# Projections of q, k and v as three float32r products on halves

## What was changed

The weights and the shifted tokens are kept as two float32r parts each: a high part, which ScalarE writes with a copy, and a low part, which GpSimd writes as the value less the high part. A projection is the sum of three products. The two shifting DMAs for `xs` are gone; ScalarE reads `hT` at the shifted offset. The copies of the next layer's weights are moved from the end of the slot to its middle. The probabilities `pr` have one buffer in place of two, and `csq`, `rstd` and `xg` share the memory of `gl` and `cen`, with other waits.

```diff
@@
-        wqkv_s = sb("wqkv_s", [P, 3 * IN])
+        w_hi = sb("w_hi", [P, 3 * IN], F32R)
+        w_lo = sb("w_lo", [P, 3 * IN], F32R)
...
-        xs = sb("xs", [P, L])
+        xs_hi = sb("xs_hi", [P, L], F32R)
+        xs_lo = sb("xs_lo", [P, L], F32R)
...
-        pr = sb("pr", [P, 2, 2, CH, WIN])
+        pr = sb("pr", [P, 2, CH, WIN])
...
-        csq = sb("csq", [P, GT])
-        rstd = sb("rstd", [P, GT])
         xn = cen
-        xg = sb("xg", [P, GT])
+        xg = cen
         gl = sb("gl", [P, FC, GT])
+        csq = gl[:, 0, :]
+        rstd = gl[:, 1, :]
@@ block.sync
-            def shifted(n, b, half):
...
-                for s in range(2):
-                    lo, off = 64 * s, 1 - s + half * GT
-                    sp.dma_start(xs[lo:lo + 64, half * GT:(half + 1) * GT],
-                                 hT[lo:lo + 64, b, off:off + GT]).then_inc(xs_in, 16)
@@ block.tensor
+            def product(out, j, col):
+
+                tok, cols = slice(j * P, (j + 1) * P), slice(col, col + 512)
+                pe.matmul(out, xs_hi[:, tok], w_hi[:, cols], start=True, stop=False)
+                pe.matmul(out, xs_hi[:, tok], w_lo[:, cols], start=False, stop=False)
+                return pe.matmul(out, xs_lo[:, tok], w_hi[:, cols], start=False, stop=True)
+
             def project_q(n, j):
...
-                    mm = pe.matmul(pa[:, c, :], xs[:, j * P:(j + 1) * P], wqkv_s[:, c * 512:(c + 1) * 512], start=True, stop=True)
+                    mm = product(pa[:, c, :], j, c * 512)
                 mm.then_inc(proj_q, 1)
...
+                    mm = product(pb[:, c, :], j, IN + c * 512)
                 mm.then_inc(proj_k, 1)
...
+                    product(pa[:, c, :], j, 2 * IN + c * 512).then_inc(proj_v, 1)
@@ block.scalar
             def mlp_square(M):
                 act.wait_ge(f_cen, BASE + M + 1)
+                act.wait_ge(f_out, BASE + M)
...
+            def take_x(n, b, half):
+
+                act.wait_ge(f_res, BASE + 2 * n - 6)
+                act.wait_ge(proj_v, BASE + 2 * NB * n - (NB if half == 0 else 0))
+                for s in range(2):
+                    lo, off = 64 * s, 1 - s + half * GT
+                    act.activation(xs_hi[lo:lo + 64, half * GT:(half + 1) * GT], hT[lo:lo + 64, b, off:off + GT],
+                                   ACT.Copy).then_inc(xs_top, 1)
+
             def take_qk(l):
-                act.activation(wqkv_s[:, 0:2 * IN], wqkv_in[:, 0:2 * IN], ACT.Copy).then_inc(w_qk, 1)
+                act.activation(w_hi[:, 0:2 * IN], wqkv_in[:, 0:2 * IN], ACT.Copy).then_inc(w_top_qk, 1)
...
@@ slot of ScalarE
                 if body:
                     keep_v(n, j)
+                if swap is not None and j == 6:
+                    act.wait_ge(w_in, BASE + 16 * LOADS * (swap + 1))
+                    act.wait_ge(proj_k, BASE + G + 2)
+                    take_qk(swap)
+                    act.wait_ge(rot_k, BASE + G + 2)
+                    take_rot(swap)
+                if swap is not None and j == 7:
+                    act.wait_ge(proj_v, BASE + 2 * G + 2)
+                    take_v(swap)
+                if body and j == 0:
+                    take_x(n, b, 1)
+                if body and j == 4 and following is not None:
+                    take_x(n + 1, following, 0)
                 if ahead:
                     roots(na, ja)
...
-                if swap is not None and j == 6:
...
@@ block.vector
                     if s == 0:
-                        dve.wait_ge(p_turned, BASE + 2 * G - 2)
-                    dve.tensor_tensor(pr[:, j % 2, s, :, :], psc[:, s, :].rearrange("p (h k) -> p h k", k=WIN),
+                        dve.wait_ge(p_turned, BASE + 2 * G)
+                    dve.tensor_tensor(pr[:, s, :, :], psc[:, s, :].rearrange("p (h k) -> p h k", k=WIN),
...
-                dve.wait_ge(f_xg, BASE + M)
+                dve.wait_ge(f_a, BASE + FC * M)
@@ block.gpsimd
+            def rest_x(n, b, half):
+                for s in range(2):
+                    lo, off = 64 * s, 1 - s + half * GT
+                    pool.wait_ge(xs_top, BASE + 4 * n + 2 * half + s + 1)
+                    pool.tensor_tensor(xs_lo[lo:lo + 64, half * GT:(half + 1) * GT], hT[lo:lo + 64, b, off:off + GT],
+                                       xs_hi[lo:lo + 64, half * GT:(half + 1) * GT].bitcast(F32),
+                                       ALU.subtract).then_inc(xs_in, 1)
+                    pool.wait_ge(xs_in, BASE + 4 * n + 2 * half + s + 1)
+
+            def rest_qk(l):
+                pool.wait_ge(w_top_qk, BASE + l + 1)
+                pool.tensor_tensor(w_lo[:, 0:2 * IN], wqkv_in[:, 0:2 * IN], w_hi[:, 0:2 * IN].bitcast(F32),
+                                   ALU.subtract).then_inc(w_qk, 1)
...
@@ slot of GpSimd
                 if ahead:
                     add(na, ja, 0)
                     add(na, ja, 1)
-                if swap is not None and j in (2, 4):
-                    tables(swap, j // 2 - 1)
+                if swap is not None and j in (2, 3):
+                    tables(swap, j - 2)
+                if swap is not None and j == 6:
+                    rest_qk(swap)
+                if swap is not None and j == 7:
+                    rest_v(swap)
+                if j == 0:
+                    rest_x(n, b, 1)
+                if j == 4 and following is not None:
+                    rest_x(n + 1, following, 0)
                 if ahead:
                     scale(na, ja, 0)
                     scale(na, ja, 1)
...
@@ start of GpSimd
             pool.wait_ge(pads, BASE + 1)
+            rest_x(0, 0, 0)
+            rest_qk(0)
+            rest_v(0)
             tables(0, 0)
             tables(0, 1)
```

More of the change, by code:

```diff
@@ L729, in deep_layers @@
         tabled = sem("tables_scaled")
-        xs_in = sem("xs_in")
+        xs_top = sem("xs_high_part")
+        xs_in = sem("xs_low_part")
+        w_top_qk = sem("w_qk_high_part")
+        w_top_v = sem("w_v_high_part")
         proj_q = sem("q_projected")
@@ L877, in round_ @@
                             mlp_shift(n - 1, before, 1)
-                        shifted(n, b, 1)
                     if j == 4:
                         mlp_shift(n, b, 0)
-                        if not last:
-                            shifted(n + 1, ahead, 0)
                     if j == 6 and fetch is not None:
@@ L897, in _ @@
             load(0)
-            shifted(0, 0, 0)
             sp.wait_ge(w_mlp, BASE + 1)
@@ L922, in project_q @@
                 if j % 4 == 0:
-                    pe.wait_ge(xs_in, BASE + 64 * n + 32 + 8 * j)
+                    pe.wait_ge(xs_in, BASE + 4 * n + 2 + j // 2)
                 for c in range(2):
-                    mm = pe.matmul(pa[:, c, :], xs[:, j * P:(j + 1) * P], wqkv_s[:, c * 512:(c + 1) * 512], start=True, stop=True)
+                    mm = product(pa[:, c, :], j, c * 512)
                 mm.then_inc(proj_q, 1)
@@ L929, in project_k @@
                 for c in range(2):
-                    mm = pe.matmul(pb[:, c, :], xs[:, j * P:(j + 1) * P], wqkv_s[:, IN + c * 512:IN + (c + 1) * 512],
-                                   start=True, stop=True)
+                    mm = product(pb[:, c, :], j, IN + c * 512)
                 mm.then_inc(proj_k, 1)
@@ L936, in project_v @@
                 for c in range(2):
-                    pe.matmul(pa[:, c, :], xs[:, j * P:(j + 1) * P], wqkv_s[:, 2 * IN + c * 512:2 * IN + (c + 1) * 512],
-                              start=True, stop=True).then_inc(proj_v, 1)
+                    product(pa[:, c, :], j, 2 * IN + c * 512).then_inc(proj_v, 1)
             def turn_qk(n, j, part):
@@ L987, in turn_p @@
                         mm = pe.transpose(ptr[:, s, i * P:(i + 1) * P],
-                                          pr[:, j % 2, s, 2 * i:2 * i + 2, :].rearrange("p a k -> p (a k)"), ident[:, :])
+                                          pr[:, s, 2 * i:2 * i + 2, :].rearrange("p a k -> p (a k)"), ident[:, :])
                     mm.then_inc(p_turned, 1)
@@ L1199, in exps @@
                     act.wait_ge(less, BASE + 2 * G + s + 1)
-                    p = pr[:, j % 2, s, :, :].rearrange("p a k -> p (a k)")
+                    p = pr[:, s, :, :].rearrange("p a k -> p (a k)")
                     act.activation(p, p, ACT.Exp).then_inc(exped, 1)
@@ L1241, in take_v @@
             def take_v(l):
-                act.activation(wqkv_s[:, 2 * IN:3 * IN], wqkv_in[:, 2 * IN:3 * IN], ACT.Copy).then_inc(w_v, 1)
+                act.activation(w_hi[:, 2 * IN:3 * IN], wqkv_in[:, 2 * IN:3 * IN], ACT.Copy).then_inc(w_top_v, 1)
             def take_o(l):
@@ L1250, in take_mlp, with slot @@
                 act.activation(vec[:, :], vec_in[:, :], ACT.Copy).then_inc(w_mlp, 1)
-            def slot(n, j, ahead=True, body=True, behind=True, feed=True, swap=None, fresh=None):
+            def slot(n, j, b, following, ahead=True, body=True, behind=True, feed=True, swap=None, fresh=None):
                 G = n * NB + j
```

(50 more changed lines are left out.)

## What the kernel has to compute

```python
def attn_layer(x, Wqkv, qs, ksc, Wo):
    b, n, _ = x.shape
    qkv = x @ Wqkv                                 # 128 -> 3 x 1024
    q, k, v = jnp.split(qkv, 3, -1)
    q, k, v = (sh(q), sh(k), sh(v))
    q = l2norm(q) * qs
    k = l2norm(k) * ksc
    ...
    q = q * cos * scale + rotate_half(q) * sin * scale
    k = k * cos * inv + rotate_half(k) * sin * inv
    out = local_attention(q, k, v)
    return out.transpose(0, 2, 1, 3).reshape(b, n, INNER) @ Wo

for i in range(DEPTH):                             # DEPTH = 6
    x = attn_layer(shift_tokens(x), Wqkv[i], q_scale[i], k_scale[i], Wo[i]) + x
    x = ffn_layer(shift_tokens(x), ln_g[i], ln_b[i], W1[i], b1[i], W2[i], b2[i]) + x
```

## Where the time went without the edit

| what | before |
|---|---|
| median of three runs | 4621.94 us (4614.85 to 6304.89) |
| profiled execution, its own time | 4637.47 us |
| its span | 4635.7 us |
| mean granted TensorE clock | 0.939 |
| TensorE matmul (PE) busy | 3975.0 us (86%) |
| TensorE weight load (PEld) busy | 2532.7 us (55%) |
| VectorE (DVE) busy | 3143.6 us (68%) |
| ScalarE (ACT) busy | 2529.2 us (55%) |
| GpSimd (POOL) busy | 2050.2 us (44%) |

### Its profile

One profiled execution on the slowest core, in us unless ns is written; L12 is line 12 of the kernel. 1 busy time (PEld: TensorE's weight loads), 2 busy tenths in 40 slices (PEclk: granted clock), 3 DMA queues, 4 the chain that ended last, 5 costly groups with the idle time before them and its releaser, 6 DMA issues. The chain is left out here.

```text
span 4635.7 us, 152069 instructions
## 1 busy us (share of the span) xinstructions
PE 3975.0 (86%) x65488; PEld 2532.7 (55%) x65488; DVE 3143.6 (68%) x5691; ACT 2529.2 (55%) x4127; POOL 2050.2 (44%) x1002
## 2 busy tenths in 40 slices
PE   3488888568999899999899999999998999899997
PEld 2133333246666666666666656666665666666664
DVE  7366666556777677777677767677776777677763
ACT  2143443335665656566666566555665565656553
POOL 1100000045555555555555555555555555555552
PEclk7698998779999999999999999999999999999998
DMA  2321220023121222222221212222122222121212
GB/s 78 48 38 28 36 37 14 19 65 84 48 56 46 53 83 52 52 52 54 80 52 48 55 45 56 77 54 57 48 53 80 55 52 52 48 52 48 55 48 67
DMA packets 168742, 246.15 MB, mean 53 GB/s; under 512 B 44694, under 2 KB 70932, under 8 KB 166292
## 3 DMA queue, kind: packets, MB, share of 16 engines
q1 hardware_dynamic: 168084, 236.48, 21.0%
HBM read 49.31 MB, written 10.49 MB: 13 GB/s over the span
## 5 line engine op out<-in xcount | busy, mean ns | idle before, releaser
L1545 POOL TENSOR_TENSOR qkr<-byc,rn 128x1024 f32<-128x1024 f32 x384 | 722.0, 1901 | 1080.1 <-DVE rn L640 1074.7
L1538 POOL TENSOR_TENSOR byc<-byc,bys 128x1024 f32<-128x1024 f32 x384 | 909.9, 2370 | 372.7 <-DVE byc L1352 370.0
L559 DVE TENSOR_REDUCE mx<-p_max 128x1 f32<-128x512 f32 (+3 forms) x768 | 397.1, 553 | 282.9 <-PE p_max L412 153.2
L1006 PEld LDWEIGHTS ptr<-pT,v_win 64*64 64x64 f32 x18432 | 403.9, 138 | 212.4 <-issue 207.6
L546 ACT ACTIVATE p_t<-p_exp 128x1024 f32<-128x1024 f32 (+1 forms) x320 | 289.4, 937 | 419.2 <-PE p_exp L441 303.1
L1006 PE MATMUL ptr<-pT,v_win 64*64 64x32 f32 x18432 | 437.1, 223 | 89.8 <-issue 89.4
L1162 ACT ACTIVATE qT<-ptr 128x512 f32<-128x512 f32 x384 | 208.7, 595 | 495.6 <-PE ptr L952 483.9
L952 PEld LDWEIGHTS ptr<-ident,qkr 128*128 128x128 f32 x3072 | 362.2, 142 | 213.1 <-issue 186.1
L1360 DVE TENSOR_REDUCE ss<-sq 128x16 f32<-128x1024 f32 x384 | 460.0, 1215 | 0.0
L1017 PE MATMUL psc<-oT,wo_s 128*128 128x128 f32 x3072 | 396.6, 284 | 63.8 <-ACT oT L1207 63.8
L1017 PEld LDWEIGHTS psc<-oT,wo_s 128*128 128x128 f32 x3072 | 382.9, 199 | 125.1 <-issue 123.2
(11 more groups left out here) (150 smaller groups left out, 7402.4 us busy)
## 6 DMA issues: line engine op xcount, KB each, us to landing
v_win<-v_s SPq DMA_DIRECT2D x768, 128.0 KB, 2.4
v_win<-v_s SPq DMA_DIRECT2D x768, 64.0 KB, 2.0
xs<-h_t SPq DMA_DIRECT2D x96, 128.0 KB, 2.3
q_stack<-qk_parts SPq DMA_DIRECT2D x144, 64.0 KB
k_stack<-qk_parts SPq DMA_DIRECT2D x144, 64.0 KB
wqkv_in<-in_L_ffn_Wqkv SPq DMA_DIRECT2D x6, 1536.0 KB
qk_parts<-parts SPq DMA_DIRECT2D x16, 384.0 KB, 2.9
rot_next<-c_rotary SPq DMA_DIRECT2D x6, 1024.0 KB
```

The lines of the kernel that those rows point to most:

```text
L559: dve.tensor_reduce(mx[:, c0 // 512, h, I:I + 1], p_max[:, n % 2, 0:c1 - c0], X, ALU.max)\
L1006: mm = pe.matmul(ptr[64 * s:64 * s + 64, a, pp * P + W * r:pp * P + W * r + W], v, pT[at:at + 64, s, pp, W * r:W * r + W], start=True, sto ...
L1538: pool.tensor_tensor(byc[:, j % 2, part, :], byc[:, j % 2, part, :], bys[:, part, :], ALU.add).then_inc(added, 1)
L1545: pool.tensor_tensor(qkr[:, part, :].rearrange("p (h d) -> p h d", d=HD), byc[:, j % 2, part, :].rearrange("p (h d) -> p h d", d=HD), rn[: ...
```

## On the chip

Run time went down by 2.8%.

The changed kernel takes 4493.96 us (median; 4488.67 to 4501.53) against 4622.25 us for the kernel before: a ratio of 0.9722, with a 95% interval of 0.9697 to 0.9746. It is 2.8% faster, 128 us by the medians. One slow run of the kernel before, of 6304.89 us, is left out of the ratio. The profiled executions lie 144 us apart, since the one of before (4637.47 us) was above its median, and that of after (4493.88 us) was not.

A forecast was written before the change was run, and what follows sets the result against it. The prediction took TensorE to bound the deep layers. Of 245 us saved, 81 for k and a tenth of the remaining 165 were taken off: 4622 - 148 + 10 = about 4480 us, range 4390 to 4610.

The forecast's parts named there:

- TensorE bounds the block at the projections: In the deep layers, TensorE sets the time; the vector engine idles 1.53 us before the q rotation until a projection lands.
- A float32r product streams at the bf16 pace, 0.21 us: In each projection, three float32r products take 0.64 us against 0.85 for one float32 product, saving 245 us in all.
- What k saves is given back to the wait of v for the q square: Before the v projection, k's saving of 0.42 us a block, 81 us in all, is lost in waiting, leaving 165 us.
- A tenth off for other waits: Across the blocks, a tenth of the remaining 165 us is lost as other waits close up.
- 10 us for the remainders of the first weights: At the kernel's start, making the low parts of the first weights adds 10 us.
- GpSimd and ScalarE hide the new work, and one buffer of probabilities costs nothing: Subtractions fit GpSimd's 6.80 us idle before scaling q and k; single probabilities are free, their transposes already preceding the next scores.

## Looking back

### Why the kernel became faster, and why the prediction held

The main cause of the gain is that three float32r products take less of TensorE's time than one float32 product, 0.70 us against 0.85 us. With all three projections put back to one float32 product, and the halves, the copies, GpSimd's new work and the single buffer of probabilities left in place, the kernel took 0.9988 of the time before (0.9971 to 1.0005), where the whole change took 0.9722. The rest of the change, taken together, neither bought nor cost time that can be measured. Put back one at a time, q cost 46 us, k 33 us and v 18 us by the ratios; these do not add up to the 123 us lost with all three back, and TensorE's clock, which drops now and then to its lower level, differed between these runs. In blocks without such a drop, q, k and v cost 50, 24 and 39 us in 192 blocks, each with a standard error (the scatter of a mean) of some 12 us.

The prediction said 4480 us, and 4494 us was measured. Step by step:

- *TensorE bounds the block at the projections.* This held in part. In one block of each kernel VectorE idles 1.22 us before the rotation of q, against 1.53 us before the change. But taking 0.49 us from v in every block, by projecting half its columns, brought only some 32 us of 94, so a part of each block is by now bound behind v.
- *A float32r product streams at the bf16 pace, 0.21 us.* This term was mis-sized by a little. Successive starts are 0.23 us apart with 512 columns and 0.12 us with 256, so the pace goes with the columns, and at 512 columns it is 0.02 us a product slower than bf16. Three take 0.70 us against 0.85 us, a gain of 0.15 to 0.16 us a product and about 180 us in all, where the prediction had 245. What it had not counted came back at the seams: turning q, ahead of k, and the output projection, ahead of q, became 0.08 us shorter in the median (0.87 to 0.79 and 1.86 to 1.78 us). The Trainium skill, TensorE: Matmul & The Clock Gate, section Back-to-back issue gap, gives the gap of an isolated matmul at full clock as N / 2.4 + 2.5 ns. By that formula, 512 columns are an estimated 216 ns and 256 columns 109 ns; the trace has 232 and 118 ns for float32r, some 8% more, and the measured pace is what counts.
- *What k saves is given back to the wait of v for the q square.* This held for most of it. Between 1200 and 4600 us that wait went from 52.3 to 119.5 us. With k cut to a single product, TensorE did 0.89 us less in each block, the wait rose to 266.5 us, and the kernel was no faster (0.9748 against 0.9722). v cannot start until VectorE has rotated q out of the shared PSUM banks and ScalarE has squared it, and k and the two turnings only fill that time. The Trainium skill, Perfetto Trace Analysis, section Identifying the Most-Contended Engine, says that matmul busy time is not a good measure of how close TensorE is to its roofline. What this case adds is that the busy share does not tell what a cut is worth either: PE is the busiest engine at 83%, and 0.89 us a block of it could go without any gain. What the step missed is a second reader of k. VectorE waited 30.4 us for k before its rotation in the kernel before, and not at all after. With k alone put back to float32, VectorE waited 24.5 us again and the kernel was 0.7% slower, although the wait of v had taken up all that k added. So a part of what k saves did reach the end; that it did so through VectorE is argued from place and size, not tried.
- *A tenth off for other waits.* This was too simple. With v alone put back to float32, v took 0.32 us more in each block, of which 0.20 us reached the end of a block without a drop of the clock.
- *10 us for the remainders of the first weights.* This fits. The first turning of q started at 972.09 us after the change and at 965.74 us before it, although the copy of the weights began 2.4 us earlier, so the remainders cost about 9 us.
- *GpSimd and ScalarE hide the new work, and one buffer of probabilities costs nothing.* This held, taken together: with the products put back and this work left in, the time was that of before. But a gain that the prediction did not count stands in that sum: five waits for the next layer's weights, 15.3 us in all, are gone with the earlier copies.

That the sum came out so close is partly luck. With the measured pace in place of the assumed one, the prediction's own working gives 180 us less 60 for k, less a tenth, less 10 us: 98 us, or about 4524 us. The measured 4494 us lies 30 us under that. A part of v's saving did not reach the end, but terms that the prediction did not have more than made up for it: the 15 us of waits for weights, the part of k's saving that reached the end, the shorter seam ahead of q (0.08 us a block, about 15 us), and perhaps TensorE's clock. Counting only blocks in which the granted clock stayed at its upper level, and weighing the four kinds of block alike, a block took 18.19 us before and 17.62 us after; times 192, that is 110 us, with a standard error of some 15 us. The remaining 34 us of the 144 between the two profiles lie almost all in blocks with a drop of the clock. The time at the lower level, from 1060 us to 60 us before the end, was 164 us before and 137 us after, which at half the clock is worth at most an estimated 14 us; with v put back it was 85 us, with k put back 154 us. What the drops gave is read from the traces, not tried: no run changed the clock alone.

### What to carry to other kernels

Before pricing a shorter operation, look for what ends the wait right behind it: here a third of the saved work lay between the q projection and a reader of its result, and most of it went into that wait. An experiment that cuts such work to almost nothing tells this better than one that puts a little back, since differences of half a per cent drown in side effects of clock and order. And look at every engine that reads the shorter operation's result, as VectorE read k. Float32r in three products paid here with the halves made on engines that wait anyway; what it is worth without such engines no run here shows.

### What the runs showed of the hardware

The TensorE clock drops in the middle of busy blocks. Here are TensorE's timeline around such a pause in the kernel after and its granted clock in four stretches (stretch, length, busy us of PE, PEld, DVE, ACT and POOL with counts, granted clock, DMA share, GB/s):

```profile
2833.95 1.95 PE L1035 MATMUL pb<-cen,w_s 128*128 128x512 f32 x4
...
2840.96 0.19 PE L1001 MATMUL ptr<-pT,v_s 64*64 64x32 f32 x1 [2.16 <-issue]
...
2842.12 3.22 PE L1035 MATMUL pb<-cen,w_s 128*128 128x512 f32 x4
```

```profile
2835.90:2839.30 3.40, 2.84 (x191) 2.34 (x190) 1.52 (x3) 2.20 (x3) 0.00 (x0) 1.00 0.93 210
2839.30:2842.70 3.40, 1.74 (x69) 1.46 (x69) 2.11 (x6) 0.54 (x2) 1.09 (x1) 1.00 0.21 39
2842.70:2846.10 3.40, 3.40 (x9) 1.86 (x8) 0.72 (x1) 2.95 (x5) 2.67 (x2) 0.50 0.92 318
2846.10:2849.50 3.40, 3.40 (x26) 3.09 (x26) 1.89 (x5) 0.78 (x3) 0.11 (x1) 0.99 0.83 195
```

TensorE idles 2.16 us in the middle of the values, and then the clock falls from 2.4 to 1.2 GHz (0.50) while the engine is busy again. Four matmul records of the feed-forward take 3.22 us, most of it in that stretch, where four of the same shape took 1.95 us shortly before. Of 33 such drops from 1060 us to 60 us before the end, 26 came at most 2.1 us behind a pause of 0.4 to 2.2 us inside the values, or during one. How many there are varies between kernels that differ by a few matmuls in each block (19 to 39), and between executions of one kernel the time and the mean clock vary: the ten runs with all projections in float32 went from 4602.91 to 4629.33 us, with mean clocks of 0.940 and 0.937. In this kernel a variant's time is not known to better than some 0.3% without its clock beside it.

The trace names no engine behind these pauses, but its DMA records show what comes ahead of them. Queue q8 carries packets of 16 KB that the profile calls instruction packets (packets, MB, share of the DMA engines' time):

```profile
q8 instruction: 532, 8.72, 0.8%
```

In the kernel after, 109 pauses of over 0.4 us lie between two matmuls of the values or two of the scores, 109 us in all. Every one of them ended 1.2 to 1.6 us after such a packet had landed; in the pause shown, a packet landed at 2839.72 us and the next matmul started at 2840.96 us. Of all matmuls of these phases, only 11% start 1.1 to 1.7 us after a packet. In the kernel before it is 101 of 101. So TensorE seems to have waited there for its next instructions. No run changed this, and which engine's instructions a packet holds is not in the record.
